# Refining the inverse norms of two attention layers on GpSimd in place of VectorE

### Which function is being tuned?

```python
x = L0_attn_x                                     # 16 x 256 x 128
h = layernorm(x) * (1 + ca) + sa
x = x + ga * causal_attention(h)                  # 16 heads, d_k 8, d_v 64
h = layernorm(x) * (1 + cb) + sb
x = x + gb * ffn(h)

def _layer(x, ...):                               # ffn: two such layers
    h = shift_token(x)
    q, k, v = split(h @ wqkv)                     # 8 heads of 64
    q = l2norm(q) * qs
    k = l2norm(k) * ksc                           # l2norm(t) = t / max(|t|, 1e-12)
    q, k = rotary_xpos(q, k)
    o = local_attention(q, k, v)                  # window 64, looks one window back
    x = x + o @ wo
    h = layernorm(shift_token(x)) * lg + lb
    a, g = split(h @ w1 + b1)
    return x + (a * gelu(g)) @ w2 + b2
```

### What was edited?

The Newton step moves from VectorE (three operations, two of them with two arithmetic steps and a tensor operand) to GpSimd (four operations: square, product with `ss`, scale and add, product with `rn`). On GpSimd two new machines, `i` and `j`, step it for the two sequences. VectorE's sequence of steps for a layer gets two steps fewer, and those that wait for the refined norms count four signals for each refinement. The orders of all four engines are new; on GpSimd two of the four steps of `scales` (letter `l`, the tables times the query and key scales) now stand among the first letters.

```diff
--- before.py
+++ after.py
@@ -83,18 +83,18 @@
 
 ORDER = {
     "pe": (
-        "aaaasaaasatatstbtbtvtbbtstbtbtvtstbtbtvtstaatvtstaaataaatsatatvtatavtatabbtatatvatabtsvaabbbsbbtbatb"
-        "tvtbbavbbaaabaabbbaasbabaaasatatbtvatavbbbbababaabbsbaabbbsbbbtbtbbbbasbtvbtsvtbataaatvatbavbbbababa"
+        "aaaasaaasatatstbtbtvtbbtstbtbtvtstbtbtvtstaatvtstaaataaatsatatvtatatvatabbtatatvatabtsvababbsbbtbtbt"
+        "vtbabavbbaaabababbaasabbaaasattbatvatbbvabbababaabbsbaabbbsbbbbtbbbtbastbvbtsvtaatbaatvatbavbbbababa"
         "aaabbbbbbbb"),
     "act": (
-        "aaaaaaeeeaeeakeeebebkeebbbbcekeeecbebkeeeecekeceeeeekeaeaacaaeakeeaaacakaaaacecaaeebebbbbbbbbaabaabb"
-        "abbabbeeeaeaaaabbababaaabbaaeebbebbbbbbbbebebeeeaaaaabbbabbb"),
+        "aaaaaaeeeaeeakeeebebkeebbbbcekeebecekbeeceeekeeeeceeekaeaacaakeaeecaaaakaaaacecaaeebebbbbbbbbaababab"
+        "bbaabbeeeaeaaaabbabababaabaaeebbebbbbbbbbeebbeeeaaaaabbbabbb"),
     "dve": (
-        "aammmamramrmmmakrkmrkmmbmkrkbkmrmmmkbrkkmmrmkmrbkkmrmmmrkmkmmkmarrmkmrkakmmxrxkaarakxkaaakaxkakmrmmr"
-        "bkrmkrkbckbyybbcbbaybybabmaaamaramrkrmkxrkxckaaacxbaaxaabambbbmbbrmryybbrbkbybbybmbkmrkmcrkmrckrmkar"
-        "kckcaabaaababbbbb"),
+        "aammammrammrmmakrkmkmmrbmkrbkkmmrmmkrbkkmrmmkmbrkmkmrmmkmrkmmkrmarmrkmkakmmxkrxaarakxkaaxkakkmmrmrbk"
+        "rmkrkbkcbyybbcyabbybamaaamaramrkrmkxrkcxkaaacxbaxaabmbbbmbbrmryyrbbbybkbbykmrmkmcrkmrckrmkarkckcabaa"
+        "aabbabbbb"),
     "pool": (
-        "nnnnnnlnnnnonlllnnnannaaaaaaannnnbbbbbbbbnnnnaaaaaaaannbbbnbbbbbnnnnn"),
+        "lnlnnnnonnnnnnllnnnanniaaaaiaaannnnjbbbbbjbbbnnnniaaaaaiaaannbnjbbbbjbbbnnnnn"),
 }
 
 
@@ -394,7 +394,7 @@
                                             ALU.add).then_inc(S["l_added"][s], 1)
                     yield
                     pool.wait_ge(S["l_added"][s], k + 1)
-                    pool.wait_ge(S["l_newton"][s], 3 * (2 * l + n // NT + 1))
+                    pool.wait_ge(S["l_newton"][s], 4 * (2 * l + n // NT + 1))
                     scaled = rot1[s][:, n, UW // 2:].rearrange("p (h d) -> p h d", d=DH)
                     nc.gpsimd.tensor_tensor(scaled, scaled, rn[s][:, n, HL // 2:].rearrange("p (h b) -> p h b", b=1).broadcast_to(
                         scaled.shape), ALU.mult).then_inc(S["l_rawk"][s], 1)
@@ -416,7 +416,21 @@
                 nc.gpsimd.tensor_tensor(ga, sign, size, ALU.mult).then_inc(gated, 1)
                 yield
 
-            follow("pool", o=gates(), l=scales(), n=norms(), a=keys(0), b=keys(1))
+            def refine(s):
+                for k in range(2 * DEPTH):
+                    of = slice(k % 2 * NT, (k % 2 + 1) * NT)
+                    a, b, r = rn[s][:, of, :], rsq[s][:, of, :], S["l_newton"][s]
+                    pool.wait_ge(S["l_rn"][s], 2 * k + 2)
+                    nc.gpsimd.tensor_tensor(b, a, a, ALU.mult).then_inc(r, 1)
+                    pool.wait_ge(r, 4 * k + 1)
+                    nc.gpsimd.tensor_tensor(b, b, ss[s][:, of, :], ALU.mult).then_inc(r, 1)
+                    pool.wait_ge(r, 4 * k + 2)
+                    nc.gpsimd.tensor_scalar(b, b, -0.5, 1.5, ALU.mult, ALU.add).then_inc(r, 1)
+                    pool.wait_ge(r, 4 * k + 3)
+                    nc.gpsimd.tensor_tensor(a, a, b, ALU.mult).then_inc(r, 1)
+                    yield
+
+            follow("pool", i=refine(0), j=refine(1), o=gates(), l=scales(), n=norms(), a=keys(0), b=keys(1))
 
         N_ZERO = NS
 
@@ -906,7 +920,7 @@
                     slot, c, p = i % NR[1], (i - NC) // 2, (i - NC) % 2
                     s, l, g = half_of(c)
                     dve.wait_ge(scored, NQ + c + 1)
-                    need("l_newton", s, 3 * (2 * l + g + 1))
+                    need("l_newton", s, 4 * (2 * l + g + 1))
                     if i >= NC + NR[1]:
                         dve.wait_ge(turned, i - NR[1] + 1)
                     for t in range(NT):
@@ -1013,21 +1027,7 @@
                     need("l_ss", s, l * NU + (g + 1) * NT)
                     V_.tensor_scalar(ss[s][:, of, :], ss[s][:, of, :], NORM_EPS2, None, ALU.max).then_inc(S["l_max"][s], 1)
 
-                def refine(g):
-
-                    n = 2 * l + g
-                    of = slice(g * NT, (g + 1) * NT)
-                    need("l_rn", s, 2 * n + 2)
-                    V_.tensor_tensor(rsq[s][:, of, :], rn[s][:, of, :], rn[s][:, of, :], ALU.mult).then_inc(S["l_newton"][s], 1)
-                    need("l_newton", s, 3 * n + 1)
-                    V_.scalar_tensor_tensor(rsq[s][:, of, :], ss[s][:, of, :], -0.5, rsq[s][:, of, :], ALU.mult, ALU.mult
-                                            ).then_inc(S["l_newton"][s], 1)
-                    need("l_newton", s, 3 * n + 2)
-                    V_.scalar_tensor_tensor(rn[s][:, of, :], rsq[s][:, of, :], 1.5, rn[s][:, of, :], ALU.add, ALU.mult
-                                            ).then_inc(S["l_newton"][s], 1)
-
-                for step, n in ((sums, 0), (sums, 1), (bound, 0), (refine, 0), (sums, 2), (sums, 3),
-                                (bound, 1), (refine, 1)):
+                for step, n in ((sums, 0), (sums, 1), (bound, 0), (sums, 2), (sums, 3), (bound, 1)):
                     step(n)
                     yield
 
```

### What does the profiler show before the change?

The page is one execution under the profiler, slowest core; times in us unless marked ns, Lnnn a source line. Parts: engine busy times, 40 slices in busy tenths (PEclk is TensorE's granted clock), DMA queues, the critical chain, the costliest instruction groups (busy, mean ns, idle before and its releaser), DMA issues.

```text
span 163.7 us, 3822 instructions; the slowest of 8 cores (163.2 to 163.7 us)
## 1 busy us (share of the span) xinstructions
PE 151.1 (92%) x1263; PEld 102.9 (63%) x1263; DVE 123.6 (76%) x463; ACT 122.6 (75%) x401; POOL 76.6 (47%) x100
## 2 busy tenths in 40 slices
PE   7999999999999999998998998997997689999992
PEld 5974565666855657776476754664852267787781
DVE  1366897797978996588896399998499989965271
ACT  3478998998998865986367999078997579746850
POOL 0004746766995877552353525518525686520000
PEclk9999999999999999999999999999999999999999
DMA  5999930000000002000001100002000020000011
GB/s 134 238 313 318 319 115 0 4 0 0 6 0 0 2 2 68 0 4 0 2 0 24 44 0 0 4 0 66 0 6 0 0 64 4 0 4 0 0 32 32
DMA packets 3282, 7.39 MB, mean 45 GB/s; under 512 B 576, under 2 KB 1728, under 8 KB 3136
## 3 DMA queue, kind: packets, MB, share of 16 engines
q1 hardware_dynamic: 2672, 6.50, 13.6%
q10 hardware_dynamic: 592, 0.66, 1.5%
HBM read 5.84 MB, written 0.26 MB: 37 GB/s over the span
## 4 chain that ended last, share of the span: by engine, by line
PE 69%; DVE 21%; ACT 4%; issue 4%; DVEq 0%
PE ps_t L488 10%; PE ps_d L619 8%; PE ps_d L636 7%; PE ps_v L508 7%; PE ps_s L473 5%; PE ps_v L434 5%; DVE rots L1039 5%; DVE prob_local L915 5%; PE ps_d L680 5%; PE ps_s L457 4%; PE ps_v L528 3%; PE ps_d L598 3%; DVE probT L934 3%; PE ps_d L661 3%; DVE ss L1008 2%
## 5 line engine op out<-in xcount | busy, mean ns | idle before, releaser
L379 POOL TENSOR_TENSOR prob_causal<-prob_causal,inv_causal 128x256 f32<-128x256 f32 (+1 forms) x32 | 25.7, 829 | 23.2 <-DVE inv_causal L941 23.2
L713 ACT ACTIVATE prob_causal<-prob_causal,nmx_causal 128x128 f32<-128x128 f32 x64 | 28.2, 447 | 1.9 <-DVE nmx_causal L901 1.9
L934 DVE COPY probT<-ps_t 128x384 f32<-128x384 f32 (+1 forms) x40 | 24.2, 606 | 6.9 <-PE ps_t L488 6.6
L636 PE MATMUL ps_d<-w_qkv,hs 128*128 128x512 f32 x48 | 25.2, 614 | 1.4 <-DVE rots L1039 1.4
L385 POOL TENSOR_TENSOR prob_local<-prob_local,inv_local 128x512 f32<-128x512 f32 x16 | 16.6, 1040 | 21.2 <-DVE inv_local L945 21.0
L721 ACT ACTIVATE prob_local<-prob_local,nmx_local 128x128 f32<-128x128 f32 x64 | 24.8, 391 | 2.3 <-DVE nmx_local L915 2.1
L915 DVE CUSTOM_DVE_ANT_0 prob_local<-ps_s,masks,rn 128x128 f32<-128x128 f32 x64 | 18.5, 345 | 8.2 <-PE ps_s L473 8.2
L393 POOL TENSOR_TENSOR rots<-rots 128x512 f32<-128x512 f32 x16 | 20.4, 1274 | 7.4 <-DVE rots L1039 7.4
L1039 DVE TENSOR_TENSOR rots<-ps_d,table 128x1024 f32<-128x1024 f32 x16 | 19.3, 1215 | 0.3 <-ACT squares L800 0.3
L488 PEld LDWEIGHTS ps_t<-tables,prob_causal 128*128 128x128 f32 x96 | 10.4, 141 | 11.9 <-DVE probT L934 7.1
L800 ACT ACTIVATE squares<-ps_d 128x512 f32<-128x512 f32 x16 | 9.5, 593 | 10.7 <-PE ps_d L636 5.5
(11 more groups left out here) (131 smaller groups left out, 319.4 us busy)
## 6 DMA issues: line engine op xcount, KB each, us to landing
w_qkv<-in_wqkv SPq DMA_DIRECT2D x1, 1536.0 KB, 13.5
vl<-vl SPq DMA_DIRECT2D x8, 128.0 KB, 2.3
w<-in_w SPq DMA_DIRECT2D x1, 768.0 KB, 17.0
w_v<-in_wv SPq DMA_DIRECT2D x1, 512.0 KB, 7.0
w_oa<-in_wo_a SPq DMA_DIRECT2D x1, 512.0 KB, 10.0
w_ol<-in_wo_l SPq DMA_DIRECT2D x1, 512.0 KB, 14.6
w<-in_w SPq DMA_DIRECT2D x1, 384.0 KB, 17.2
tables<-in_tables SPq DMA_DIRECT2D x1, 320.0 KB, 8.1
```

What stands on the lines that cost most here:

```text
L379: last = nc.gpsimd.tensor_tensor(p, p, inv[0][:, two, t:t + 1].broadcast_to(p.shape), ALU.mult)
L636: return mm(bank[s], hs[s][:, t * P:(t + 1) * P], w_qkv[:, l, c * UW:(c + 1) * UW], start=True, stop=True)
L713: A(p[:, cols], p[:, cols], ACT.Exp, scale=-1.0, bias=nmx[0][:, slot, t:t + 1], accum_out=sums[0][:, slot, t:t + 1]).then_inc(exped, 1)
L934: V_.tensor_copy(probT[m][:, i % NPT[m], :], ps_t[:, 0:n]).then_inc(kept, 1)
```

### What were the times without the change?

| | |
|---|---|
| median of 3 runs | 165.85 us (165.8 to 165.99) |
| the profiled execution | 165.64 us |
| its span on the slowest core | 163.7 us (163.2 to 163.7 over the cores) |
| TensorE busy | 151.1 us, 92% of the span |
| VectorE busy | 123.6 us, 76%, 463 instructions |
| ScalarE busy | 122.6 us, 75% |
| GpSimd busy | 76.6 us, 47%, 100 instructions |
| chain that ended last | PE 69%, DVE 21%, ACT 4%, issue 4% |

### What did the forecast say?

VectorE was taken to set the pace late in the kernel, busy 11.40 of 12 us between 122 and 134 us. 1.1 us off, 0.4 back, 0.7 net: 165.85 to about 165.2 us, range 164.3 to 166.2.

### Faster or slower?

The kernel now needs 0.95% more time.

The changed kernel takes 167.41 us (median of 4 runs, 167.34 to 167.68) against 165.82 us for the kernel before (4 runs, 165.75 to 165.99) on the same chip: 1.6 us more, a ratio of 1.0095, 95% interval 1.008 to 1.011. Its profiled execution took 167.68 us.

What follows compares the result with a forecast made beforehand.

Steps and rivals of the forecast that it cites:

- At most 1.1 us is there to win: Two of eight VectorE refinements lie in the chain of waits, 0.50 us at 109.25 and 0.60 at 127.44; six give slack.
- About 1.1 us against 0.6: Each refinement: four GpSimd operations on 128x16, estimated 0.23 us each, about 1.1 us with waits, against 0.6 on VectorE.
- I put 0.4 us of it on the path: Norms 0.5 us later delay key scaling, transposes and scores; much hides behind TensorE's other work, 0.4 us counts.
- the way that the prediction named for the other side: Second layer's late halves: three delays of 0.5 us or more outweigh 1.1 us, giving 166.3 us; slower by over 0.2%: 0.22.
- GpSimd has the room for the 9 us in all: GpSimd, over the whole kernel, can take in the added refinement work of eight times four operations, 9 us.
- the table products that now come first on GpSimd: At the head of GpSimd's order; claimed to change nothing, since GpSimd is idle then.

### Why was the prediction wrong?

**"At most 1.1 us is there to win": measured, nothing.** This is the step that failed first. The prediction took two VectorE refinements that lie in the chain of waits, 0.50 us at 109 us and 0.60 at 127, for time that their removal gives back. With every refinement left out, on all engines, the stretch from 95.62 to 115.05 us, which holds the first, took 19.43 us as before: VectorE idled 0.48 us there for ScalarE's squares. In the stage that holds the second VectorE reached the next sum earlier and idled 0.60 us for squares; its next step towards the norms, the bound on the second pair of sums, started 11.24 us after the last score products ahead of the stage, against 11.23 before. A chain of waits shows the one way that ended last; a second way of nearly the same length, from a product of TensorE over ScalarE's squares to VectorE, stood beside it at both places.

**"About 1.1 us against 0.6" for one refinement: right.** Four operations on 128x16 took 204 to 223 ns each and 1.1 us together. The Trainium skill ("GPSIMD Engine Reference", section 3.1) gives two software hops to dispatch each GpSimd instruction, and about twice VectorE's time for an addition of two tensors of 2048 elements. The trace agrees with a fixed cost in that 128x16 takes hardly more than 128x4 (217 against 202 ns), but at this size VectorE needed 172 ns, not half.

**"I put 0.4 us of it on the path": mis-sized.** Moving the refinement alone, with all orders of before, took 167.18 us against 165.89, 1.3 us more. With the two of sequence 1's second layer put back on VectorE it took 165.95 against 165.91. So these two of eight cost nearly all of it: 1.2 us by these times, 1.13 by the stretches between TensorE's score products on a core whose clock held, where the other six cost 0.2. (In two of the four executions with all eight on GpSimd one or two cores also lost time to a lower clock; the other two took 166.83 and 166.91 us.) In their stage, the last QKV stage of the kernel, GpSimd then worked from 127.29 to 136.93 us without a pause over 0.14 us. A refinement stands there with 1.25 us in a series that the last scores wait for, where GpSimd used to wait for VectorE's 0.6 us. That is the way that the prediction named for the other side, with two delays and not three; it was given too small a chance. "GpSimd has the room for the 9 us in all" was an average over the kernel, where that one stage counted.

**The new orders were not priced.** The prediction spoke only of the table products that now come first on GpSimd and put them at nothing; no run moved them alone, and the stretch behind them, from 45.07 to 63.71 us, became 0.15 us shorter with all changes together. In the changed kernel the orders trade one cost for others. In the last stage they get back 0.4 us: with the orders of before put back there the changed kernel took 167.79 us. At the first layer's layernorm they lose 0.6: with one value product put back behind the layernorm's second product on TensorE, and its copy on ScalarE, it took 166.82 us. The 0.46 us by which the stretch from 95.62 to 115.05 us is longer are read from the two traces and not tested. TensorE waits longer for normalised probabilities, since a product that stood ahead of their transposes now comes behind them (before, then changed, core 7):

```profile
99.54 0.63 PE L488 MATMUL ps_t<-tables,prob_local 128*128 128x128 f32 x4 [0.20 <-POOL prob_local L385]
100.23 0.63 PE L502 MATMUL ps_t<-tables,prob_local 128*128 128x128 f32 x4 [1.06 <-POOL prob_local L385]
```

Of this 0.25 us are left when VectorE starts the bound on the sums (16.37 us into the stretch, 16.12 before). The bound itself then took 0.48 us, before 0.28, beside a GpSimd scaling, and ended 0.45 us later than before.

**The main cause.** The change is slower because what it takes from VectorE was worth nothing, and what it gives GpSimd lands, for two of eight refinements, on the engine that sets the end of the last QKV stage. At equal orders that costs about 1.2 us: 167.18 us with all eight on GpSimd, 165.95 with those two on VectorE. The new orders ease that stage by 0.4 us and lose elsewhere. By the stretches the changed kernel's 1.6 us are 0.7 in the last QKV stage, 0.65 at the first layer's layernorm, where moving one product back gave 0.6 us, and 0.46 from 95.62 us on, untested, less 0.15 early in the kernel.

### What carries over to other kernels?

Before an operation in the chain of waits is counted as a gain, look at what its successor would wait for without it; here rival ways of nearly equal length took all of 1.1 us. An engine's room is to be read in the stage where the work lands and in its own order: the second refinement of the last stage stood behind a key sum and began 1.1 us after its norms were there (133.14 against 132.04 us). And when an offload needs new orders, try each alone and in the critical stage: two refinements of eight carried nearly all of the cost of the move.

### What did the runs show of the hardware?

- A VectorE operation on 128x16 in SBUF stalls beside a GpSimd operation that was running when it started. The bound on the sums takes 0.17 us, but 0.60 at 86.70 us and 0.48 at 112.67 in the changed kernel (all on core 7). It took 0.68 and 0.57 with the refinement on GpSimd and the orders of before, 0.87 and 0.74 without a refinement, and 1.25 and 0.83 with the new orders and the refinement on VectorE. Each time it ended 0.02 to 0.04 us after that GpSimd operation. In the changed kernel:

```profile
112.50 0.61 POOL L399 TENSOR_TENSOR rots<-rots,rn 128x256 f32<-128x256 f32 x1
112.67 0.48 DVE L1028 TENSOR_SCALAR ss<-ss 128x16 f32<-128x16 f32 x1
```

  The stall is inside the operation's time and not an idle time ahead of it, so a chain of waits counts it as work. The kernel without a refinement has less work and took 166.76 us against 165.91; its only two longer stretches, by 0.42 and 0.58 us, are those with its two stalls. The Trainium skill ("SBUF — State Buffer", section "Who interferes with whom") says that VectorE in a two-port mode, as a scalar form in SBUF can be, and GpSimd take a shared pair of ports for a whole instruction each, and that the later one fully blocks. By that rule the traces agree, down to the end that the stalled operation shares with its rival.
- What an overlap costs depends on its moment: at 131.28 us with the refinement on GpSimd and the orders of before the bound started 0.10 us before GpSimd's running operation ended, and took its 0.17 us. At 86.74 us in the same kernel it took 0.68 us, and the scores behind it came no later than before. Shifts of some tenths of a microsecond thus decide whether half a microsecond is lost.
- In that kernel's profiled execution TensorE's granted clock fell on cores 0 and 2 and not on the others. The windows of core 0 (columns as in the earlier trace rows):

```profile
130.00:132.00 2.00, 0.97 (x5) 0.42 (x4) 1.87 (x4) 0.69 (x2) 2.00 (x3) 1.00 0.00 0
132.00:134.00 2.00, 1.33 (x8) 0.70 (x9) 1.70 (x10) 1.67 (x5) 1.93 (x3) 0.83 0.57 131
134.00:136.00 2.00, 2.00 (x34) 1.67 (x34) 0.00 (x0) 1.47 (x8) 1.68 (x5) 0.50 0.00 0
136.00:138.00 2.00, 2.00 (x24) 1.83 (x26) 1.79 (x10) 1.03 (x4) 1.92 (x3) 0.82 0.03 8
```

  It was granted 0.50, the 1.2 GHz level, from 134 to 136 us, after TensorE had been busy for 0.97 and 1.33 of 2 us. The 32 score products took 1.98 us there against 1.10 on core 7, and the last two groups of score products lay 0.48 us further apart on core 0 (5.70) than on core 7, whose clock was granted in full throughout. Why these two cores and not the others is not shown: core 7 was busy for 0.66 and 1.65 us of the same two windows. The executions of 167.5 us are those with such a core, those of 166.8 and 166.9 without. Beside this kernel only the one with the same order in this stage, the changed kernel with the last stage's orders of before, had such cores. So a longer wait of TensorE can cost more than itself; that the waits of this stage are the reason is not shown.
